# Second half of K as block products for pairs of heads, with half of V kept in DRAM

## What was changed

The second half of k of two heads (an even head and the next one) becomes one unit of 7 block products, of a second kind "B", beside the unit "A" of before; heads 14 and 15 keep the plain groups for it. All units form one stream over the heads, and the number of fill matmuls of each step comes from a new table. The sums of tokens that the B units need (SO1, SO2, SO4, and one written over LN1T) are those that the V projection forms for its last four rows of tiles, kept in place; one of them is undone by VectorE in head 13. To make room, V of heads 8 to 15 goes to DRAM in tiles of 128 KB from a staging buffer during the V projection and comes back in two loads in heads 3 and 7. The denominators of a head move from the fill's banks to the scores' banks 0 and 1 in step 3 of the next head, and the reciprocals are cut in two. The weights of q and k have four buffers in place of three, and the loads of w_o are laid out anew.

```diff
+    vtd = nc.dram_tensor("vtd", [2, 128, 16 * 512], BF16).ap()
...
-    VT = at("vt", VT_O, 32768, BF16)
+    VT = at("vt", VT_O, 16384, BF16)
+    SO1, SO2, SO4 = (at("so%d" % k, VT_O + 32768 + 8192 * n, 4096, BF16) for n, k in enumerate((1, 2, 4)))
+    VSTG = at("vstg", VT_O + 57344, 4096, BF16)
...
-    FILL = [6, 5, 5, 6, 5, 5, 5, 6, 6, 5, 6, 6, 5, 6, 6, 5]
-    LASTFILL = [6, 5, 5, 6, 5, 5, 3, 3, 3, 3, 3, 3, 3, 3, 2, 2]
+    FILLS = [[7] * 16] + [[5, 5, 5, 6] * 4] * 12 + [[5, 4, 5, 4] * 4] * 2 + [[6, 5, 5, 6, 5, 5, 3, 3, 3, 3, 3, 3, 3, 3, 2, 2]]
...
+    def v_tile(r, b):
+
+        return 2 * r + b if r < 4 else 4 + r + 4 * b
...
+    UNITS = [("B", 0)]
+    for h in range(1, H):
+        UNITS.append(("A", h))
+        if h % 2 == 0 and h < 14:
+            UNITS.append(("B", h))
+    UNIT = {x: u for u, x in enumerate(UNITS)}
...
+    def unit_weights(u):
+
+        kind, h = UNITS[u]
+        return (("k", h), ("q", h)) if kind == "A" else (("k", h + 1), ("k", h))
...
+                elif p == 7:
+                    lhs = LN1T.r(q * 2048 + v_tile(r, 1) * 128, 128)
                 else:
-                    lhs = VS[r % 2].r({5: 0, 6: 1, 7: 2, 3: 3}[p] * 1024 + q * 128, 128)
+                    lhs = {5: SO1, 6: SO2, 3: SO4}[p].r(q * 512 + (r - 4) * 128, 128)
...
+            own = UNITS[u][0] == "A"
+            t0 = 0 if own else 1024
...
-                        rhs = LN1T.r((kc + (8 if p in (2, 4) else 0)) * 2048 + (512 if p in (4, 7) else 0), 512)
+                        rhs = LN1T.r((kc + (8 if p in (2, 4) else 0)) * 2048 + t0 + (512 if p in (4, 7) else 0), 512)
                     else:
-                        rhs = {3: SX4, 5: SX1, 6: SX2}[p].r(kc * 512, 512)
+                        rhs = ({3: SX4, 5: SX1, 6: SX2} if own else {3: SO4, 5: SO1, 6: SO2})[p].r(kc * 512, 512)
...
-        def denominators(h, hf, b):
+        def denominators(h):
             te.wait_ge(vR, 3 * h + 3)
-            if h < H - 1:
-                if hf == 0:
-                    te.wait_ge(sG, late_keys(h + 1, 0) + 1)
-                else:
-                    te.wait_ge(vDC, 2 * h + 1)
-            elif hf == 0:
+            te.wait_ge(sE, 16 * h + 19)
+            for hf in range(2):
+                ins = mm(PS.r(hf * 512, 512), ONES.r(0, 128), RB.r(hf * 512, 512), True, True)
+            ins.then_inc(tDn, 1)
+
+        def last_denominators(hf):
...
+            if h and i == 4:
+                te.wait_ge(vDC, 2 * h)
+            elif n >= 2:
                 te.wait_ge(sE, n - 1)
...
-        def fill_of(h):
-            for q in range(2):
-                yield from group(late_keys(h, q))
-            if h < H - 1:
-                yield from unit(h)
-            else:
-                for n in (0, 1):
-                    for kc in range(14):
-                        oproj(n, kc)
-                        yield
+        def stream():
+            for u in range(len(UNITS)):
+                yield from unit(u)
+                if UNITS[u] in (("A", 14), ("A", 15)):
+                    for q in range(2):
+                        yield from group(late_keys(UNITS[u][1], q))
+            for n in (0, 1):
+                for kc in range(14):
+                    oproj(n, kc)
+                    yield
...
+        fill = stream()
         for h in range(H):
-            fill = fill_of(h)
             for i in range(16):
                 scores(h, i)
-                for f in range((FILL if h < H - 1 else LASTFILL)[i]):
-                    if h >= 1 and i in (3, 4) and f == 4:
-                        denominators(h - 1, i - 3, chain_bank(h))
+                if h >= 1 and i == 3:
+                    denominators(h - 1)
+                for f in range(FILLS[h][i]):
                     next(fill)
...
+            ve.tensor_copy(sum_at(h, hf).r(0, 512), PS.r(hf * 512, 512)).then_inc(vDC, 1)
+
+        def inverse(h, hf, q):
+            rc = sum_at(h, hf)
+            ve.wait_ge(vDC, 2 * h + hf + 1)
+            ins = ve.reciprocal(rc.r(256 * q, 256), rc.r(256 * q, 256))
+            if q:
+                ins.then_inc(vRec, 1)
...
+                if (h, i) == (13, 10):
+                    far = (LN1T(1024 + 512 * k, (2048, 8), (1, 512)) for k in range(2))
+                    x11, x21 = far
+                    ve.wait_ge(tU, U_AT[(UNIT[("B", 12)], 7)])
+                    x_sum(x21, x11, x21, ALU.subtract)
...
+        for r in range(8):
+            for p in (2, 7, 3, 4):
+                if p == 4:
+                    ye.wait_ge(sW, V_COPY[(r, 4)])
+                else:
+                    ye.wait_ge(vW, V_ADD[(r, p)])
+                g, tile = {2: 0, 4: 0, 7: 1, 3: 1}[p], v_tile(r, int(p in (7, 4)))
+                ye.dma_start(bass.AP(vtd.tensor, g * 128 * 8192 + tile * 512, [[8192, 128], [1, 512]]),
+                             v_out_at(r, p)).then_inc(dVS[r % 2], 16)
         for h in range(12):
             ye.wait_ge(vO, 2 * h + 2)
             ye.dma_start(otd[h, :, :], OT.r((h % 4) * 1024, 1024)).then_inc(dOS[h % 4], 16)
+            if h in (3, 7):
+                ye.wait_ge(tPV, 16 * h + 16)
+                for k in range(2):
+                    ye.wait_ge(dVS[k], 256)
+                ye.dma_start(VT.r((h // 4) * 8192, 8192), vtd[h // 4, :, :]).then_inc(dVR[h // 4], 16)
```

More of the change, by code:

```diff
@@ L90, in build_nc @@
     XN = at("xn", OT_O + 24576, 4096, BF16)
-    W = at("w", W_O, 6144, BF16)
+    WSL = [at("wsl%d" % i, o, 2048, BF16) for i, o in enumerate((W_O, W_O + 4096, W_O + 8192, VT_O + 57344))]
     WV = at("wvs", R_O, 16384, BF16)
@@ L120, in build_nc @@
     NBF = at("nbf", C_O + 1680, 8, F32)
[L122 to L125, removed]
+    WOA = at("woa", VT_O, 8192, BF16)
+    WOB = at("wob", VT_O + 32768, 12288, BF16)
+    WOL = [at("wo%d" % (10 + i), o, 2048, BF16) for i, o in enumerate(
+        (VT_O + 61440, W_O, W_O + 4096, VT_O + 57344, X_O, X_O + 4096))]
     XR = at("xr", LN1T_O + 16384, 6144, F32)
@@ L131, in build_nc @@
     WX = [at("wx%d" % i, o, 2048, BF16) for i, o in enumerate(
-        [LN1T_O + 4096 * i for i in range(3)] + [VT_O + 49152])]
+        [LN1T_O + 4096 * i for i in range(4)])]
     S1, S2, S3, S4, R0, R1, S5 = range(7)
@@ L176, in build_nc @@
     dWV3 = [sem("dWV3%d" % i) for i in range(2)]
-    dW = [sem("dW%d" % i) for i in range(3)]
-    dWO = [sem("dWO%d" % i) for i in range(7)]
+    dW = [sem("dW%d" % i) for i in range(4)]
+    dWO = [sem("dWO%d" % i) for i in range(8)]
+    dVS = [sem("dVS%d" % i) for i in range(2)]
+    dVR = [sem("dVR%d" % i) for i in range(2)]
     dXR = [sem("dXR%d" % i) for i in range(3)]
@@ L188, in build_nc @@
     dRL = [sem("dRL%d" % i) for i in range(4)]
-    dRL7 = [sem("dRL7%d" % i) for i in range(4)]
     dY = [sem("dY%d" % i) for i in range(NQC)]
@@ L280, in v_bank, with v_out_at @@
         return 4 * (r % 2) + {2: 2, 5: 1, 3: 1}.get(p, 0)
+    def v_tile(r, b):
+        return 2 * r + b if r < 4 else 4 + r + 4 * b
+    def v_out_at(r, p):
+        return VSTG.r((4 * (r % 2) + (2, 7, 3, 4).index(p)) * 512, 512)
+    UNITS = [("B", 0)]
[4 more added lines that the diff above has]
+    UNIT = {x: u for u, x in enumerate(UNITS)}
     U_ORDER = (1, 2, 6, 5, 7, 3, 4)
-    U_AT = {(u, p): 7 * u + n + 1 for u in range(H - 1) for n, p in enumerate(U_ORDER)}
@@ L284, in build_nc @@
-    U_COPY = {(u, p): 4 * u + n + 1 for u in range(H - 1) for n, p in enumerate((1, 6, 5, 4))}
-    U_ADD = {(u, p): 3 * u + n + 1 for u in range(H - 1) for n, p in enumerate((2, 7, 3))}
-    U_SUM = {(u, p): 4 * u + n + 1 for u in range(H - 1) for n, p in enumerate((5, 6, 7, 4))}
+    U_AT = {(u, p): 7 * u + n + 1 for u in range(len(UNITS)) for n, p in enumerate(U_ORDER)}
+    U_COPY = {(u, p): 4 * u + n + 1 for u in range(len(UNITS)) for n, p in enumerate((1, 6, 5, 4))}
+    U_ADD = {(u, p): 3 * u + n + 1 for u in range(len(UNITS)) for n, p in enumerate((2, 7, 3))}
@@ L288, in late_keys, with side_bank @@
+    U_SUM = {(u, p): 4 * u + n + 1 for u in range(len(UNITS)) for n, p in enumerate((5, 6, 7, 4))}
     def late_keys(h, q):
-        return 4 + 2 * h + q
+        return 4 + 2 * (h - 14) + q
     def group_bank(gn):
[L293 to L296, removed]
+        return (6, 7, 6, 7, 7, 6, 6, 7)[gn]
     def chain_bank(u):
+        return 6 + u % 2
+    def side_bank(u):
         return 7 - u % 2
-    def side_bank(u):
-        return 6 + u % 2
@@ L304, in w_landed, with w_slot, w_at @@
[L304 to L308, removed]
+    def w_slot(kind, h):
+        return {("q", 0): 0, ("k", 0): 1, ("k", 1): 2, ("q", 1): 3}[(kind, h % 2)]
+    def w_landed(kind, h):
+        return dW[w_slot(kind, h)], 16 * (h // 2 + 1)
+    def w_at(kind, h, off, n):
+        return WSL[w_slot(kind, h)].r(off, n)
+    def unit_weights(u):
+        kind, h = UNITS[u]
+        return (("k", h), ("q", h)) if kind == "A" else (("k", h + 1), ("k", h))
@@ L310, in ot_at @@
+    ENDINGS = []
+    for u in range(len(UNITS)):
+        for p in U_ORDER:
+            ENDINGS += [None] * 7 + [(u, p)]
```

(244 more changed lines are left out.)

77 lines of the change are left out of this document (33 added, 44 removed).

## What the kernel has to compute

```python
q = (ln(x) @ w_q.T).reshape(B, S, 16, 128)      # S = 2048, D = 2048
k = (ln(x) @ w_k.T).reshape(B, S, 16, 128)
v = (ln(x) @ w_v.T).reshape(B, S, 16, 128)
p = softmax(q k^T / sqrt(128))                   # per head
x = x + ln((p v) @ w_o.T)
h = ln(x)
x = x + ln((silu(h @ w_gate.T) * (h @ w_up.T)) @ w_down.T)   # 2048 -> 8192 -> 2048
```

## Where the time went without the edit

| | |
|---|---|
| time of three runs | 2101.01, 2102.32, 2341.85 us (median 2102.32) |
| profiled execution, its own time | 2103.01 us |
| its span, slowest core | 2100.6 us (cores 2096.5 to 2100.6) |
| TensorE matmuls | 2037.2 us busy, 97%, 9528 instructions |
| VectorE | 1187.5 us busy, 57% |
| ScalarE | 733.2 us busy, 35% |
| GpSimd | 128.2 us busy, 6% |
| chain that ended last | PE 93%, DMA 3%, DVE 2%, issue 1% |
| DMA | 225.26 MB in 47648 packets |

### Profiler output for the unedited kernel

How to read it: one execution, slowest core, us unless ns; L and a number is a source line. 1 busy time by engine, 2 the same in 40 slices (tenths; PEclk the granted TensorE clock), 3 DMA queues, 4 the chain that set the end, 5 groups by cost and what they waited for, 6 DMA issues and landing times.

```text
span 2100.6 us, 29345 instructions; the slowest of 8 cores (2096.5 to 2100.6 us)
## 1 busy us (share of the span) xinstructions
PE 2037.2 (97%) x9528; PEld 935.1 (45%) x9720; DVE 1187.5 (57%) x1678; ACT 733.2 (35%) x1030; POOL 128.2 (6%) x183
## 2 busy tenths in 40 slices
PE   5999999999999999999999999999999999999996
PEld 3544444444444444444444444444444444444442
DVE  6624357767676776665554345554355543455667
ACT  3511166666666663332221222211222211222203
POOL 0100000000000000000000000001010001100003
PEclk9999999999999999999999999999999999999998
DMA  9740021422423264345744668619798349896297
GB/s 265 174 73 1 3 35 35 77 49 41 76 41 65 49 147 139 144 101 95 126 81 92 169 121 135 106 21 159 126 158 135 66 69 168 142 177 115 52 253 207
DMA packets 47648, 225.26 MB, mean 107 GB/s; under 512 B 4240, under 2 KB 4240, under 8 KB 34448
## 3 DMA queue, kind: packets, MB, share of 16 engines
q0 software_dynamic: 34112, 152.09, 44.0%
q1 hardware_dynamic: 13392, 71.31, 9.8%
HBM read 312.54 MB, written 45.09 MB: 170 GB/s over the span
## 4 chain that ended last, share of the span: by engine, by line
PE 93%; DMA 3%; DVE 2%; issue 1%; ACT 0%; DVEq 0%; SPq 0%; ACTq 0%; POOLq 0%
PE ps L800 34%; PE ps L483 28%; PE ps L899 13%; PE ps L640 9%; PE ps L566 5%; PE ps L951 5%; DMA slot<-wg 1%; DMA accd<-to 1%; DMA wvs<-wv 1%; DMA xs<-xb 1%; DVE st L1006 1%; DVE x L1458 0%; DVE xn L1262 0%; DVE to L1430 0%; ACT tu L1601 0%
## 5 line engine op out<-in xcount | busy, mean ns | idle before, releaser
L1692 ACT ACTIVATE pt<-ps,kon 128x1024 bf16<-128x1024 f32 x256 | 284.9, 1114 | 176.8 <-PE ps L483 127.9
L899 PE MATMUL ps<-slot,ao 128*128 128x512 bf16 x1317 | 289.3, 379 | 2.0 <-DVE to L1430 0.6
L800 PE MATMUL ps<-top,slot 128*128 128x512 bf16 x970 | 232.0, 379 | 6.1 <-ACT tu L1601 3.4
L800 PE MATMUL ps<-ln3t,slot 128*128 128x512 bf16 x974 | 232.4, 379 | 1.5 <-DMA slot<-wg 0.5
L800 PE MATMUL ps<-ln3t,sb 128*128 128x512 bf16 x970 | 231.9, 379 | 1.2
L899 PEld LDWEIGHTS ps<-slot,ao 128*128 128x128 bf16 x1344 | 131.4, 98 | 159.4 <-issue 1.1
L1430 DVE TENSOR_TENSOR to<-to,ps 128x512 f32<-128x512 f32 x127 | 86.3, 684 | 143.7 <-PE ps L899 119.3
L1323 DVE TENSOR_TENSOR tg<-tg,ps 128x512 f32<-128x512 f32 x93 | 63.9, 687 | 179.8 <-PE ps L800 136.7
L800 PEld LDWEIGHTS ps<-top,slot 128*128 128x128 bf16 x992 | 96.7, 98 | 123.1 <-issue 7.3
L483 PE MATMUL ps<-pt,vt 128*128 128x512 bf16 x502 | 150.1, 379 | 0.8
L483 PE MATMUL ps<-qt,kt 128*128 128x512 bf16 x501 | 149.9, 379 | 0.6
(11 more groups left out here) (162 smaller groups left out, 2417.6 us busy)
## 6 DMA issues: line engine op xcount, KB each, us to landing
slot<-wg POOLq DMA_DIRECT2D x31, 1024.0 KB, 10.8
slot<-wu POOLq DMA_DIRECT2D x31, 1024.0 KB, 10.6
slot<-wd POOLq DMA_DIRECT2D x28, 1024.0 KB, 15.8
xs<-xb SPq DMA_DIRECT2D x16, 1024.0 KB, 14.3
accd<-to POOLq DMA_DIRECT2D x16, 1024.0 KB, 16.8
w<-wq POOLq DMA_DIRECT2D x16, 512.0 KB, 6.1
w<-wk POOLq DMA_DIRECT2D x16, 512.0 KB, 6.1
xr<-xb SPq DMA_DIRECT2D x8, 1024.0 KB, 6.7
```

Source lines behind the costliest of these rows:

```text
L800: ins = te.matmul(PS.r(b * 512, 512), w_buf.r(w_off + kc * 128, 128), x_of(kc), start=start and kc == 0, stop=kc == 7, skip_group_check=no ...
L899: ins = te.matmul(PS.r(bank * 512, 512), AO.r(op * 4096 + q * 512 + c * 128, 128), w.r(q * 512, 512), start=start and q == 0, stop=q == 7, ...
L1692: se.activation(PT.r((n % 5) * 1024, 1024), PS.r((i % 2) * 1024, 1024), AF.Exp, bias=NEGSH, scale=QK).then_inc(sE, 1)
```

## Timing with the edit

Slower: a run takes 1.5% more time than it did.

The changed kernel took 2133.54 us (median), the kernel before 2102.2 us in the same comparison: a ratio of 1.0146, 95% interval 1.0132 to 1.016. It is 31.3 us slower, where 10.6 us faster was forecast. One run in four of either kernel was over 10% longer (2341.85 and 2378.2 us) and is left out of the ratio.

The account below looks back on a forecast made before the run. The prediction took TensorE to bound the kernel where the change acts: 2102.3 us less 12.1 for 56 matmuls, plus 1.5 allowed for waits, gave 2091.7 us, range 2087.5 to 2099.

Parts of the forecast that it names:

- TensorE sets the pace in the heads and in the V projection: Heads, 235 to 800 us: matmuls busy 561.93 of 565 us; V projection, 165 to 235 us: 69.63 of 70.
- 56 matmuls at 0.216 us go: Second half of k, seven pairs of heads: 64 matmuls become 56 in each, saving 12.1 us on the path.
- V's stores and reloads and the loads of weights are covered: V's trip through DRAM: its stores and reloads have whole heads to land in; no time was added for them.
- the tight place is the denominators: Scores of step 4 need two denominator copies out of their banks: 1.93 us needed, 1.94 us of matmuls to cover it.
- an allowance of 1.5 us: Time added for the tight denominator copies before the scores of step 4: 0.1 us a head, 1.5 us.
- What is added is off that path if it fits: Seven more units' sums and adds, some 34 us on VectorE, fit: VectorE busy for about 415 of 553 us.
- The way to the slower side that the prediction named: Every head: copies about 1 us late, units waiting for weights; 15 to 20 us back, near 2108 us; no separate chance.

## Looking back

### Why the prediction was wrong

The main cause of the measured outcome: in the changed kernel the adds of finished block products stand in VectorE's queue, which it works off in order, behind the reciprocals of the denominators and the sums of exponentials, and TensorE waited for them 34.3 us in 26 waits. That is more than the 12.1 us that 56 fewer matmuls bring. With the same work in another order on VectorE (adds ahead of the tree that sums the exponentials; the second reciprocal in steps 10 and 11 of a head's 16, not 6 and 8) the time fell from 2133.5 to 2099.7 us. The kernel before, with only its second division moved ahead of one add, rose from 2102.4 to 2133.1 us.

Point by point:

- That TensorE sets the pace in the heads and in the V projection, and that 56 matmuls at 0.216 us go: right. The weight loads fell from 9720 to 9664. The gain showed in part once the waits were gone: with the adds first and the reciprocals cut to one column, the rest of them left out, the kernel took 2094.5 against 2102.4 us, 8 of 12 us. The interval, 5 to 10.5 us, does not reach 12. Of the other 4 us, seven short waits that are left in the heads, 1.5 us in all with another 0.16 us at each that its record hides, make up some 2.6 us (estimate); the rest was not settled.
- That V's stores and reloads and the loads of weights are covered: right. No wait of TensorE in the heads was put down to a load, and TensorE was busy for 70.00 of 70 us in the V projection, a store landing in 1.9 us (median).
- That the tight place is the denominators, whose sums now stand in the banks of the scores until VectorE has copied them out: the arithmetic of that place held, and it was the wrong place. The scores waited for those copies twice, 0.6 us in all, against an allowance of 1.5 us.
- **The step that failed**: "What is added is off that path if it fits", judged by VectorE being busy for about 415 of 553 us; the prediction put no term for an add that comes late. A mean over 16 heads says nothing of one queue in one stretch. In VectorE's steps 3 to 9 of head 3 it was busy for 16.93 of 19.30 us, with two copies, four half reciprocals of 1.75 us, tree sums and sums of weights nearly in a row, and adds came due in steps 3, 7 and 9. The busy time did come out near the forecast, 413 us between 235 and 830 us, and 34.3 us of waits for adds arose all the same.
- The kernel before shows that even a full queue costs nothing by itself: there VectorE was busy for 13.00 of 14.10 us in the steps after the denominators came up (505.9 to 520 us), and TensorE waited for nothing. What it has in place is the order. The first reciprocal runs while TensorE takes the end of the plain groups, whose products ScalarE evicts, and the start of the unit, so no add is due. Of the unit's three adds one comes in these steps, ahead of the second reciprocal, and the other two come in steps 13 and 14 (rows below). The change takes the plain groups out of 14 heads and lets units run through every step, so that in odd heads adds come due in the very steps of the division. Its table of fills and its one stream of units showed this, and the prediction did not read it.
- The way to the slower side that the prediction named, late copies and late weights up to 2108 us, was neither the mechanism nor the size.

Two stretches of the changed kernel, from step 3 to step 9 of head 3 and just after it, and then the kernel before from 505.9 to 520 us. The columns are the stretch, its length, busy us (and instructions) of PE, PEld, DVE, ACT and POOL, the granted clock, the DMA share and GB/s:

```profile
379.90:399.20 19.30, 15.08 (x69) 6.25 (x66) 16.93 (x20) 9.94 (x11) 0.53 (x1) 1.00 0.13 18
399.20:407.50 8.30, 8.15 (x30) 3.46 (x31) 3.28 (x6) 3.63 (x4) 0.00 (x0) 0.79 0.44 92
```

```profile
505.90:520.00 14.10, 14.05 (x66) 6.43 (x66) 13.00 (x16) 8.19 (x10) 0.53 (x1) 1.00 0.22 37
```

Among the rows of these 14.10 us in the kernel before are both reciprocals (L1141) and the one add (L1191):

```profile
508.97 3.34 DVE L1141 RECIPROCAL rec<-rec 128x512 f32<-128x512 f32 x1
...
509.10 1.24 PE L483 MATMUL ps<-ln1t,w 128*128 128x512 bf16 x5
...
511.04 1.24 PE L640 MATMUL ps<-ln1t,w 128*128 128x512 bf16 x5
...
517.42 0.68 DVE L1191 TENSOR_TENSOR kt<-ut,ps 128x512 bf16<-128x512 f32 x1
...
519.22 3.34 DVE L1141 RECIPROCAL rec<-rec 128x512 f32<-128x512 f32 x1
```

L483 is here the last of a plain group, L640 the unit. In the changed kernel VectorE has air after step 9, 3.28 of 8.30 us busy: room for the second reciprocal was there, in steps 10 and 11.

### What to carry to other kernels

When a change removes plain matmuls and adds block products, count beside the matmuls which ones ask another engine for an eviction, in which step each eviction comes due, and what stands ahead of it in that engine's queue in that very stretch. In these kernels a long operation went free where no eviction was due behind it. Put short operations that TensorE waits for ahead of long ones that nobody waits for, and move the long ones, here 3.5 us of reciprocals, to steps without adds. Expected gains of single waits do not add up while the queue behind them stays full: the adds put first brought 6 us alone, the second reciprocal put later 20, both together 34.

### What the runs showed of the hardware

TensorE's clock fell in two places of the changed kernel. After the wait of 2.21 us that ended at 399.35, and the one of 1.30 us five us ahead of it, matmuls started 0.43 us apart until 402.8, twice the 0.216 us of full clock; the same on core 4, whose granted clock over these 8 us was 0.79 as well, and on core 6. Cores 0 to 3 and 5, with the same two waits of 1.30 and 2.20 us, kept 0.216 us. A stretch of core 7:

```profile
401.00:403.40 2.40, 2.40 (x7) 0.86 (x6) 0.54 (x1) 1.11 (x1) 0.00 (x0) 0.55 0.95 222
```

The granted clock of 0.55 is nearly the lower of the two levels, 1.2 GHz, for the whole stretch. By the Trainium skill ("TensorE: Matmul & The Clock Gate", section "What's actually happening") the array's clock has two states, 1.2 and 2.4 GHz, set by how busy it has been; the rows agree. On core 7 it fell after only two of the six like pairs of waits: over eight us from each of the six waits of 2.2 us, the mean was 0.79 twice and 1.00 four times. At 0.79 that is 1.7 us each. The heads with such a fall took 39.1 and 39.2 us, the four others of their kind 37.5 to 37.9. With the adds put first, where one wait of 3.0 to 3.5 us took the place of the pair, it fell after four of six. So waits of 1 to 3.5 us can cost TensorE more than they last, and not each time.
